# Second and third mean layer of a graph network: the two halves of a row are summed by PE, as two accumulating products with the unit matrix, instead of by DVE

**Profile.** How to read it: one execution, slowest core, us unless ns; L and a number is a source line. 1 busy time by engine, 2 the same in 40 slices (tenths; PEclk the granted TensorE clock), 3 DMA queues, 4 the chain that set the end, 5 groups by cost and what they waited for, 6 DMA issues and landing times. The chain is left out here.

```text
span 7045.1 us, 93572 instructions
## 1 busy us (share of the span) xinstructions
PE 4514.6 (64%) x17989; PEld 2656.6 (38%) x17989; DVE 4722.2 (67%) x13978; ACT 2606.9 (37%) x5243; POOL 4499.4 (64%) x4820
## 2 busy tenths in 40 slices
PE   4566653444488788755888878888866656655530
PEld 1133322333355455433444433333334444443320
DVE  6788876677544456697777769999963334445568
ACT  2244442343333333476333333333322323322237
POOL 1166666777677777633777744444457777777766
PEclk7588886777799899899999989999987778889985
DMA  3333334444477788798223222222246678889989
GB/s 116 129 99 92 98 86 143 138 133 135 120 200 196 210 255 268 249 368 318 79 80 81 81 64 76 75 75 76 75 125 199 196 225 266 269 259 311 317 292 339
DMA packets 900525, 1217.67 MB, mean 173 GB/s; under 512 B 125383, under 2 KB 532122, under 8 KB 900294
## 3 DMA queue, kind: packets, MB, share of 16 engines
q1 hardware_dynamic: 774130, 968.42, 43.9%
q0 software_dynamic: 122304, 245.49, 11.5%
q10 hardware_dynamic: 3910, 1.98, 0.1%
HBM read 789.45 MB, written 426.51 MB: 173 GB/s over the span
## 5 line engine op out<-in xcount | busy, mean ns | idle before, releaser
L1036 POOL DMA_INDIRECT pair<-sage_y,at_pair x588 | 620.1, 1055 | 200.4 <-issue 171.0
L597 POOL DMA_INDIRECT sorted<-sort_cargo,sort_place x392 | 388.9, 992 | 216.4 <-issue 114.6
L1036 POOL DMA_INDIRECT pair<-conv_y,at_pair x392 | 424.5, 1083 | 134.1 <-issue 103.4
L1028 POOL DMA_INDIRECT sage_rows<-pair,at_other x392 | 396.3, 1011 | 131.7 <-issue 117.7
L1128 PE MATMUL sage_p_m<-sage_ut,all_w 128*128 128x512 f32 x588 | 377.4, 729 | 153.4 <-DVE sage_ot L1243 150.1
L1965 ACT ACTIVATE ffn_hidden<-ffn_p_h,vec 128x512 f32<-128x512 f32 x392 | 269.4, 687 | 508.6 <-PE ffn_p_h L1931 508.6
L1931 PE MATMUL ffn_p_h<-ffn_xt,Wf 128*128 128x512 f32 x784 | 419.4, 640 | 0.9 <-ACT ffn_xt L1958 0.9
L1940 PE MATMUL ffn_p_f<-ffn_hidden,Wf 128*128 128x512 f32 x784 | 418.5, 626 | 0.0
L1834 POOL TENSOR_TENSOR ffn_shifted<-ffn_mv,eps 128x4 f32<-128x4 f32 x294 | 59.1, 201 | 552.4 <-DVE ffn_mv L1865 552.4
L1159 ACT ACTIVATE sage_ut<-sage_p_t 128x512 f32<-128x512 f32 x294 | 175.8, 598 | 610.8 <-PE sage_p_t L1114 596.9
L530 PE MATMUL sort_look<-sort_base,sort_oh_turned 128*128 128x391 f32 x784 | 355.8, 583 | 9.6 <-DVE sort_junk L483 9.6
(11 more groups left out here) (318 smaller groups left out, 14558.2 us busy)
## 6 DMA issues: line engine op xcount, KB each, us to landing
sage_a<-pair SPq DMA_DIRECT2D x196, 512.0 KB
pair<-sage_yo SPq DMA_DIRECT2D x294, 256.0 KB
pair<-layer_zeros SPq DMA_DIRECT2D x98, 512.0 KB
pair<-conv_yo SPq DMA_DIRECT2D x196, 256.0 KB
conv_a<-pair SPq DMA_DIRECT2D x98, 512.0 KB
value_a<-pair SPq DMA_DIRECT2D x98, 512.0 KB
last_a<-pair SPq DMA_DIRECT2D x98, 512.0 KB
sage_same<-same SPq DMA_DIRECT2D x147, 256.0 KB
```

What stands on the lines that cost most here:

```text
L597: pool.indirect_dma_start(out=k.sorted_dram[w][:, :], out_offset=bass.IndirectOffsetOnAxis(ap=place[w][:, s, j:j + 1], axis=0), in_=cargo[ ...
L1028: pool.indirect_dma_start(out=rows[:, b % 4, j * W:(j + 1) * W], out_offset=None, in_=source[0:NPAD, :], in_offset=bass.IndirectOffsetOnAx ...
L1036: pool.indirect_dma_start(out=halves, out_offset=bass.IndirectOffsetOnAxis(ap=k.at_pair[:, t:t + 1], axis=0), in_=y[:, b % 4, j * D:(j + 1 ...
```

**Timings so far.**

| what | value |
| --- | --- |
| time, median of 3 runs | 7053.62 us (7047.47 to 7069.69) |
| the profiled execution | 7046.85 us, span 7045.1 us |
| mean granted clock of PE | 0.846 of full speed |
| PE busy | 4514.6 us (64%) |
| DVE busy | 4722.2 us (67%) |
| ACT busy | 2606.9 us (37%) |
| POOL busy | 4499.4 us (64%) |
| `sage_h` sums on DVE (L1223), first to last start | 5744.0 to 6799.9 us, 196 of them |

**Computes.**

```python
def _sage_conv(h, src, dst, Ws, Wn, b):
    n = h.shape[0]
    msg = h[src]
    summed = jax.ops.segment_sum(msg, dst, num_segments=n)
    deg = jax.ops.segment_sum(jnp.ones(src.shape, h.dtype), dst, num_segments=n)
    neigh = summed / jnp.maximum(deg, 1.0)[:, None]
    return h @ Ws.T + neigh @ Wn.T + b

h = jax.nn.relu(_sage_conv(x, src, dst, Ws0, Wn0, b0))
prev = h
h = _sage_conv(h, src, dst, Ws1, Wn1, b1)
h = jax.nn.relu(h + prev)
return _sage_conv(h, src, dst, Ws2, Wn2, b2)
```

**Patch.** With `paired and mean` (`sage1` and `sage2`), `hs` and `h` and the two DVE sums are gone. PE multiplies each half of the rows, as the stationary operand, by the unit matrix, and accumulates the two products in PSUM: eight matrix products for a block where there were four transposes. The buffers `rows` and `a` are then freed by PE instead of DVE. The second gated convolution (`conv2`, paired but no mean) stays as it is.

```diff
+    added = paired and not mean
-        hs = sb("hs", [P, 2, BLK]) if paired else None
+        hs = sb("hs", [P, 2, BLK]) if added else None
...
-        h = sb("h", [P, 2, BLK]) if paired else None
+        h = sb("h", [P, 2, BLK]) if added else None
...
-        rows_free = rows_used if paired else e_turned
-        a_free = h_done if paired else turned
+        rows_free = rows_used if added else e_turned
+        a_free = h_done if added else turned
...
+            def turn_tile(out_, of, j):
+                if paired and not added:
+                    pe.matmul(out_, of[:, j * W:j * W + D], k.ident[:, :], start=True, stop=False)
+                    return pe.matmul(out_, of[:, j * W + D:(j + 1) * W], k.ident[:, :], start=False, stop=True)
+                return pe.transpose(out_, of[:, j * D:(j + 1) * D], k.ident[:, :])
+
             def turn_rows(b, s, turn):
-                if paired:
+                if added:
                     pe.wait_ge(rows_used, b + 1)
                 else:
                     pe.wait_ge(rows_in[s], turn * (16 * TB) + 16 * TB)
...
-                    cols = slice(j * D, (j + 1) * D)
-                    ins = pe.transpose(p_x[:, s % 2, j * P:(j + 1) * P], hs[:, s % 2, cols] if paired else rows[:, s, cols], k.ident[:, :])
+                    ins = turn_tile(p_x[:, s % 2, j * P:(j + 1) * P], hs[:, s % 2, :] if added else rows[:, s, :], j)
...
             def turn_in(n, q, turn):
-                if paired:
+                if added:
                     pe.wait_ge(h_done, n + 1)
                 else:
                     pe.wait_ge(a_in[q % 4], uses(q, turn) * 16 + 16)
...
-                    cols = slice(j * D, (j + 1) * D)
-                    ins = pe.transpose(p_t[:, j * P:(j + 1) * P], h[:, q % 2, cols] if paired else a[:, q % 4, cols], k.ident[:, :])
+                    ins = turn_tile(p_t[:, j * P:(j + 1) * P], h[:, q % 2, :] if added else a[:, q % 4, :], j)
...
-            if paired:
+            if added:
                 stages += [(0, 0, add_pairs), ("n", 2, add_own)]
```

**Estimate beforehand.** POOL was taken to bound the kernel at about 10.8 us per edge block. 0 from POOL, at most about 7 us per layer from its waits and about 1 us at each layer's end, either way, gave 7051 us, between 7032 and 7075.

**Effect.** The kernel now needs 0.84% more time.

The changed kernel took 7114.89 us (median of 4 runs, 7110.28 to 7120.73) beside 7053.10 us before; the ratio is 1.0084 with a 95% interval of 1.0066 to 1.0103. The profiled execution of it took 7114.91 us, with a span of 7113.1 us, 68.0 us more than before; the mean granted clock rose from 0.846 to 0.866, PE's busy time from 4514.6 to 4784.3 us, DVE's fell from 4722.2 to 4540.2 us.

The account below looks back on a forecast made before the run.

Parts of the forecast that it names:

- POOL sets the pace, whoever sums: All three mean layers: POOL is busy about 77 of every 100 us, an edge block takes about 10.8 us.
- both engines stay under POOL's pace: Per edge block of 10.8 us, PE's work rises from 6.6 to 9.1 us and DVE's falls from 5.4 to 3.3.
- The 174.7 us that PE waited for the sum of a node block becomes room: In sage1, PE's 174.7 us of waiting for DVE's node block sum becomes room for the new matrix products.
- The price of a product: On PE, twelve added products per edge block at a transpose's 0.21 us each, 2.5 us more work.
- The way to slower that was named: Products cost 0.346 us each without overlap; PE needs 10.8 us, each of 98 edge blocks about 1 us more: 7150 us; slower 0.13.
- The sum is 0 from POOL: In the mean layers, POOL's own work changes by 0; its waits give at most about 7 us per layer.

**Why the prediction was wrong.**

The prediction said no change, 7051 us with 7032 to 7075 as its range; the kernel took 7114.89 us, 0.84% more than before the change.

**That POOL sets the pace, whoever sums, held for the kernel before and for the second mean layer.** In that layer (`sage1`) POOL went on with 77 instructions in 100 us, although PE was now busy for 89 of them. With the change in that layer alone the kernel took 7040.78 us, 0.9981 (0.9971 to 0.9991) of the time before.

**The step that failed: "both engines stay under POOL's pace", because PE comes to 9.1 and DVE to 3.3 of 10.8 us.** Each engine's sum of work was compared with POOL's pace, as if PE and DVE ran beside each other. In the third mean layer (`sage2`) they take turns: PE turns and adds the rows, then turns the output of an older block; DVE adds the residual to it, and only then the bias to a newer product, which frees the buffer for PE's next weight product. Work on either engine lengthens that loop. Its two turns per edge block took 9.6 us before where nothing else held them up, hidden under POOL's 10.8 us, and 12.4 to 12.7 us after; the layer went from 555.0 to 633.9 us. **This loop, with 78.9 us more in the third layer less 11.4 us that the second gained, is the main cause of the measured outcome.** It is shown by cutting the loop in two independent ways with all of the new products kept: with DVE's bias sum ahead of its residual sum the kernel took 7021.0 us, with two buffers for the weight product 7017.5 us. The same new order in the kernel before, without the products on PE, took 7046.07 us, 0.12% less than without it, so it is no gain of its own that happens to cover the loss. The prediction took its rows on waits from the second layer, which has no residual and no such loop, and spoke for both; in the third, a stretch before the change had PE busy for 54 and DVE for 58 of 100 us, both idle for over 40%, which fits engines that wait for each other.

**"The 174.7 us that PE waited for the sum of a node block becomes room"** held in the second layer, where that wait vanished. In the third the wait ahead of the transposes was 82.0 us before, while PE waited 138.8 us for DVE's bias sum before and 141.1 us after: the wait for the bias sum belongs to the turn-taking and gave no room. The 82.0 us did vanish, and that fits a loop that grew by 2.8 to 3.1 us per edge block, though the products took 4.05 us more of PE's order than the transposes (3 x 1.35 us).

**The price of a product was too low, and the sum came out nearly right by a second error.** Twelve more products at a transpose's 0.21 us were to cost 2.5 us per edge block. A product of f32 is two instructions where a transpose is one, and eight products took 1.79 us of PE's order where four transposes took 0.44 us: 3 x 1.35 = 4.05 us per edge block. Against it the granted clock rose, in the second layer from 0.83 to 0.97 in the same stretch, and PE's other work shrank with it (a weight product from 768 to 596 ns on the mean); the prediction had left this out. Eight DMAs of POOL now took 8 x (373.4 + 118.1) / 370 = 10.6 us, and PE came to 0.89 x 10.6 = 9.5 us per edge block, against 9.1 predicted; that the two are close is luck. As an amount the work fits under POOL's pace, as the kernels with the loop cut show.

**The way to slower that was named** (PE needs 10.8 us and has no slack for its waits in fixed order, 7150 us) has the right sign and order of size, but not the mechanism: it made PE full, and priced both layers at 1 us per edge block, where the loop needs no full engine. PE was busy for 75% in the layer that slowed, and that layer alone slowed, by 78.9 / 49 = 1.6 us per edge block.

**"The sum is 0 from POOL" missed too.** POOL's own DMAs depend on DVE's sums. In the two layers they were busy for 817.5 us before and for 791.2 us with the sums on PE and the loop cut by DVE's order, the kernel of 7021.0 us. With idle DVE sums put back into that kernel, both operands in SBUF, it was 808.6 us and the kernel 7040.14 us, 0.9972 of the kernel before on that chip; with one operand in PSUM 787.5 us and 7025.86 us, 0.9946. So the change had a gain in it, of which the loop let only the 11.4 us of the second layer show. Two thirds of the 26.3 us saved in the DMAs, and about half of the gain in time, are shown to come from DVE's operands; the rest is open.

**What to carry to other kernels.**

Before work is moved from one engine to another, follow one block around the engines and add up the loop in which they wait for each other; busy shares under the pace of a third engine say nothing about it. A stage whose engines are all partly idle, each waiting for another once per block, may be such a loop, and stages that share their code need a look each. If the loop is the limit, look for the joint that costs nothing to cut: here the order of two DVE sums, or one more PSUM buffer, turned a loss of 0.84% into a gain of 0.5%.

**What the runs showed of the hardware that was not expected.**

- POOL's issue of an indirect DMA took longer beside a DVE instruction with two SBUF operands. In the third mean layer of the kernel before it took 1.13 us on the mean beside such an instruction and 0.95 to 0.98 us otherwise; in the changed kernel a gather beside the scan took 1.81 us, one beside the bias sum, which reads PSUM, 0.95 us. Idle sums with both operands in SBUF brought the DMAs beside them to 1.12 us on the mean, the same sums with one operand in PSUM left them at 0.97 us. The timeline of the changed kernel:

```profile
6498.79 0.95 POOL L1029 DMA_INDIRECT sage_rows<-pair,at_other  x1 [0.30 <-issue]
6500.04 1.81 POOL L1029 DMA_INDIRECT sage_rows<-pair,at_other  x1 [0.30 <-issue]
...
6499.17 0.74 DVE L1248 TENSOR_SCALAR sage_ot<-sage_p_m,vec 128x512 f32<-128x512 f32 x1
6499.83 1.28 DVE L1214 TENSOR_TENSOR_SCAN sage_total<-sage_same,sage_total,sage_msg 128x512 f32<-128x512 f32 x1
```

The Trainium skill, on its page "SBUF — State Buffer", section "Who interferes with whom", says that a DVE instruction with two SBUF inputs contends with a GpSimd instruction that reads SBUF. The trace agrees, with 1.13 against 0.95 to 0.98 us; in this kernel these DMAs take their index list from SBUF.

- An f32 product with the unit matrix cost PE more than a transpose: eight products took 1.79 us of PE's order in the changed kernel (granted clock 1.00 in 6500 to 6515 us), so 0.22 us each, and four transposes 0.44 us in the kernel before (0.92 in 6505 to 6520 us), so 0.11 us each.
- In each of the two layers the granted clock was higher with the change, where PE was busier: in 6000 to 6100 us from 0.83 with PE busy for 61 us to 0.97 with PE busy for 89 us, and in 6600 to 6700 us, the third layer, from 0.95 with 54 us to 1.00 with 75 us. The busy time alone does not order these values: before the change the second layer had 0.83 at 61 us and the third 0.95 at 54 us. 1.00 is the level of 2.4 GHz, and the values below it are a mix with the level of 1.2 GHz.
